# Linear attention and a mixture of experts on one core: keys and values moved behind the queries, into four PSUM banks

**Trace summary.** How to read it: one execution, slowest core, us unless ns; L and a number is a source line. 1 busy time by engine, 2 the same in 40 slices (tenths; PEclk the granted TensorE clock), 3 DMA queues, 4 the chain that set the end, 5 groups by cost and what they waited for, 6 DMA issues and landing times.

```text
span 509.6 us, 9491 instructions
## 1 busy us (share of the span) xinstructions
PE 432.7 (85%) x2591; PEld 350.0 (69%) x2592; DVE 330.3 (65%) x1405; ACT 276.6 (54%) x633; POOL 272.3 (53%) x328
## 2 busy tenths in 40 slices
PE   4876998989898998787998999998999999889500
PEld 4645666576666666565966998995899999779400
DVE  6697797979797887962574325852232227795776
ACT  4453566666565566543643556543455555456824
POOL 4000015555555545556566777767777777767700
PEclk9997999999999999997999999999999999999955
DMA  7872001111111101135742765556567669976373
GB/s 233 275 291 84 2 6 43 48 41 42 41 42 47 42 35 42 47 112 164 207 125 68 218 184 168 176 181 203 150 208 201 194 189 376 314 254 216 118 275 142
DMA packets 41622, 73.92 MB, mean 145 GB/s; under 512 B 8803, under 2 KB 23782, under 8 KB 40422
## 3 DMA queue, kind: packets, MB, share of 16 engines
q1 hardware_dynamic: 32870, 54.48, 34.8%
q0 software_dynamic: 8704, 18.89, 10.2%
HBM read 45.82 MB, written 27.53 MB: 144 GB/s over the span
## 4 chain that ended last, share of the span: by engine, by line
PE 53%; DVE 20%; DMA 12%; issue 5%; SPq 4%; POOL 3%; ACT 2%; DVEq 1%; POOLq 0%; ACTq 0%
PE bank_p L828 10%; PE bank_g L828 10%; PE bank_h L838 10%; PE bank_g L686 5%; PE bank_h L686 4%; DVE st_r L1137 3%; PE bank_t L817 3%; DMA u_rows<-routed_dram 3%; PE bank_p L622 3%; DVE keep L1251 2%; PE bank_t L728 2%; POOL routed_dram L588 2%; DMA keep<-in_L_attn_x 2%; DMA slots_dram<-keep 2%; DVE hid_s L1228 2%
## 5 line engine op out<-in xcount | busy, mean ns | idle before, releaser
L578 POOL DMA_INDIRECT slots_dram<-u_rows,slot_i x128 | 124.6, 974 | 155.7 <-DVE u_rows L1389 76.7
L838 PEld LDWEIGHTS bank_h<-wdn,hid_s 128*128 128x128 f32 x576 | 74.9, 191 | 4.6 <-issue 1.2
L828 PE MATMUL bank_p<-xbT,wgu_slots 128*128 128x256 f32 x288 | 75.1, 384 | 2.7 <-DVE hid_s L1217 2.7
L838 PE MATMUL bank_h<-wdn,hid_s 128*128 x576 | 75.7, 275 | 0.7 <-issue 0.7
L828 PE MATMUL bank_g<-xbT,wgu_slots 128*128 128x256 f32 x288 | 75.2, 384 | 0.7 <-issue 0.7
L828 PEld LDWEIGHTS bank_p<-xbT,wgu_slots 128*128 128x128 f32 x288 | 55.1, 192 | 11.3 <-DVE hid_s L1217 3.8
L1217 DVE TENSOR_TENSOR hid_s<-act_s,bank_p 128x512 f32<-128x512 f32 x36 | 24.7, 687 | 55.1 <-PE bank_p L828 38.1
L828 PEld LDWEIGHTS bank_g<-xbT,wgu_slots 128*128 128x128 f32 x288 | 49.9, 194 | 4.7 <-issue 0.9
L1217 DVE TENSOR_TENSOR hid_s<-q_e,bank_p 128x512 f32<-128x512 f32 x36 | 24.6, 684 | 40.7 <-PE bank_p L828 36.8
L588 POOL DMA_INDIRECT routed_dram<-pk,yi x40 | 39.4, 986 | 15.7 <-issue 8.5
L588 POOL DMA_INDIRECT routed_dram<-pqT,yi x40 | 39.6, 990 | 12.2 <-issue 10.7
(11 more groups left out here) (281 smaller groups left out, 899.8 us busy)
## 6 DMA issues: line engine op xcount, KB each, us to landing
wgu_slots<-wgu_dram SPq DMA_DIRECT2D x72, 256.0 KB
xn<-slots_dram SPq DMA_DIRECT2D x36, 144.0 KB
v<-slots_dram SPq DMA_DIRECT2D x36, 144.0 KB, 2.6
keep<-in_L_attn_x SPq DMA_DIRECT2D x8, 512.0 KB, 3.9
pair_rows<-routed_dram SPq DMA_DIRECT2D x4, 1024.0 KB, 5.8
out_dram<-keep SPq DMA_DIRECT2D x8, 512.0 KB, 7.6
wgu_dram<-keep SPq DMA_DIRECT2D x2, 1024.0 KB, 5.5
slots_dram<-u_rows,slot_i POOLq DMA_INDIRECT x128, 2.3
```

Of the source, the lines that this page charges most:

```text
L578: g.indirect_dma_start(slots_dram, bass.IndirectOffsetOnAxis(ap=slot_i[par][:, c * NT + t:c * NT + t + 1], axis=0), u_row[par][:, t, :], N ...
L828: last = mm(bank[i % 2][:, c * W:(c + 1) * W], w_unit(i)[:, which * INTER + c * P:which * INTER + (c + 1) * P], xbT[:, i % XDEEP, :], star ...
L838: last = mm(bank[:, t * E:(t + 1) * E], hid[:, i % XDEEP, c * W + t * P:c * W + (t + 1) * P], wdn[:, ds(e, 1), c * E:(c + 1) * E].rearrang ...
```

**Timings so far.**

| | before |
|---|---|
| median of 3 runs | 515.21 us (513.06 to 516.83) |
| profiled execution, its own time | 511.31 us |
| span of the profile | 509.6 us |
| TensorE clock granted, mean | 0.959 |
| PE busy | 432.7 us (85%) |
| VectorE (DVE) busy | 330.3 us (65%) |
| ScalarE (ACT) busy | 276.6 us (54%) |
| GpSimd (POOL) busy | 272.3 us (53%) |

**Computes.**

```python
# x: (8, 1024, 128); 16 heads of 8; 8 experts, 2 for each token, inner width 256
qkv = layernorm(x) @ W_qkv + b_qkv                  # q, k, v
pq, pk = elu(q) + 1, elu(k) + 1
kv = einsum('bshd,bshm->bhmd', pk, v)
z  = 1 / (einsum('bshd,bhd->bsh', pq, pk.sum(axis=1)) + 1e-6)
x  = x + layernorm(einsum('bshd,bhmd,bsh->bshm', pq, kv, z))
u  = layernorm(x)                                   # the FFN's own input
p  = softmax((layernorm(u) * ln_scale + ln_bias) @ gate_w.T)
w  = top-2 of p, normed by their sum + 1e-5
x  = x + layernorm(swiglu(u, shared) + sum_e w[:, e] * swiglu(u, expert e))
```

**Change tried.** Keys and values of sequence s+1 are computed right behind its queries, at the end of step s, in three banks of the ring and `bank_p[0]`, instead of at the head of step s+1 in two banks of `bank_p`; `k_e` has four places instead of two. All four attention products of a step are issued in one run, two in `bank_p` and two in the ring; the shared expert's second chunk waits until VectorE has read those two. On VectorE the weights of the gate move from steps 17 to 27 of the main strand to 3 to 7, phi of the queries to 13 and 16, four of the eight x statistics from about 21 to 25 to 32 to 35, the two operations on `r_4` from before `u_rows` to behind it, and four empty places are added there. Every scatter now lets two DMAs be under way, where those of the first five sequences waited for all after each four.

```diff
--- before.py
+++ after.py
@@ -61,19 +61,20 @@
 PHI_NEXT_AT = (20, 23)
 PHI_1_AT = (5, 9, 13, 16, 20)
 THIRD = 0.375
-
-X_STATS_AT = (16, 17, 18, 19, 21, 22, 24, 25)
-PHI_AT = (15, 17, 20, 23, 25, 26, 29)
-WEIGHTS_AT = (17, 19, 22, 23, 24, 25, 27)
-ROUTER_AT = tuple(range(43, 59))
-PRODUCTS_AT = (40, 47, 58, 66)
-SLOTS_AT = (59, 60, 61, 62)
+U_REST = 4
+
+X_STATS_AT = (18, 19, 21, 23, 32, 33, 34, 35)
+PHI_AT = (13, 16, 20, 22, 24, 26, 31)
+WEIGHTS_AT = (3, 4, 5, 6, 7)
+ROUTER_AT = tuple(range(47, 63))
+PRODUCTS_AT = (44, 51, 62, 70)
+SLOTS_AT = (63, 64, 65, 66)
 RANK_AT = 4
 FIRST_XNORM = 4
 STAGES = 7
 LATE = 2
 STRAND = 6
-SPLIT_STEP = 41
+SPLIT_STEP = 45
 SEVENTH = B - 2
 RANKS_OF = {5: SEVENTH, 21: B - 1}
 T_AT = (14, 16)
@@ -176,7 +177,7 @@
         xn = sb("xn", [P, NT, ROW])
         xnT = sb("xnT", [P, S])
         q_e = sb("q_e", [P, 2, 512])
-        k_e = sb("k_e", [P, 2, 2, E])
+        k_e = sb("k_e", [P, 4, 2, E])
         pqT = sb("pqT", [P, S])
         pk = sb("pk", [P, NT, E])
         v1 = sb("v1", [P, NT, ROW])
@@ -368,6 +369,14 @@
 
             return bank_t[1 if is_int(k) and k == B - 1 else 1 - i]
 
+        def kv_bank(f, i):
+
+            return ring[(2 * (f % 2) + 2 + i) % 4] if i < 3 else bank_p[0]
+
+        def attn_bank(s, i):
+
+            return bank_p[i] if i < 2 else ring[(2 * (s % 2) + 2 + i) % 4]
+
         def x_bank(n):
 
             return bank_t[0 if n < N1 else n % 2]
@@ -570,10 +579,7 @@
                 for i in range(2 * NT):
                     t, c = divmod(i, 2)
                     at = k * 2 * NT + i
-                    if (i % LANES if k < FIRST else i) == 0 and at:
-                        for lane in lane_out:
-                            pool.wait_ge(lane, 16 * (at // LANES))
-                    if k >= FIRST and i >= WINDOW:
+                    if at >= WINDOW:
                         pool.wait_ge(lane_out[(at - WINDOW) % LANES], 16 * ((at - WINDOW) // LANES + 1))
                     g.indirect_dma_start(slots_dram, bass.IndirectOffsetOnAxis(ap=slot_i[par][:, c * NT + t:c * NT + t + 1], axis=0),
                                          u_row[par][:, t, :], None).then_inc(lane_out[i % LANES], 16)
@@ -609,18 +615,20 @@
                 mm(bank_h[0][:, 0:NE], ones[:, :], gate_s[:, :], start=True, stop=True)
                 mm(bank_h[0][:, NE:2 * NE], ln_bi_w[:, :], gate_t[:, :], start=True, stop=True).then_inc(setup_ps, 1)
 
-            def attn(k, uses):
-                pe.wait_ge(kvm_sb, of(k, 1, 1))
-                pe.wait_ge(pq_sb, of(k, 2, 2))
-                for i in uses:
-                    if i < 2:
-                        pe.wait_ge(pk_sb, of(k, 4, 4))
-                    else:
-                        pe.wait_ge(att_sb, of(k, 4, i - 1))
+            def attn(k):
+                pe.wait_ge(kvm_sb, k + 1)
+                pe.wait_ge(pq_sb, 2 * k + 2)
+                pe.wait_ge(pk_sb, 4 * k + 4)
+                for i in range(4):
+                    bank = attn_bank(k, i)
+                    if k == 0 and i == 3:
+                        pe.wait_ge(setup_ps, 3)
+                    if i == 3 and has(k - 2):
+                        pe.wait_ge(sy_sb, 2 * (k - 1))
                     for h in range(2):
                         t = 2 * i + h
-                        mm(bank_p[i % 2][:, 256 * h:256 * h + E + HEADS], pqT[:, t * P:(t + 1) * P], kvm[:, :], start=h == 0, stop=False)
-                    sums = bank_p[i % 2][:, :].rearrange("p (h n) -> p h n", h=2)[:, :, E:E + HEADS]
+                        mm(bank[:, 256 * h:256 * h + E + HEADS], pqT[:, t * P:(t + 1) * P], kvm[:, :], start=h == 0, stop=False)
+                    sums = bank[:, :].rearrange("p (h n) -> p h n", h=2)[:, :, E:E + HEADS]
                     mm(sums, ones_bf[:, 0:P], eps_z[:, :, :], start=False, stop=True).then_inc(attn_ps, 1)
 
             def transpose_xn(f):
@@ -657,17 +665,21 @@
                         mm(bank_p[i][:, :], wqkv[:, 0:E], xnT[:, i * 512:(i + 1) * 512], start=False, stop=True).then_inc(q_ps, 1)
 
             def keys_values(f):
+                if f == 1:
+                    pe.wait_ge(setup_ps, 3)
+                if has(f - 2):
+                    pe.wait_ge(shid_sb, 4 * (f - 1))
                 for i in range(4):
-                    if i < 2:
-                        pe.wait_ge(pq_sb, of(f, 2, i + 1))
-                    else:
-                        pe.wait_ge(pk_sb, of(f, 4, i - 1))
+                    if i == 3:
+                        pe.wait_ge(pq_sb, 2 * f + 1)
                     for h in range(2):
                         t = 2 * i + h
-                        o = bank_p[i % 2][:, 256 * h:256 * h + 256]
+                        o = kv_bank(f, i)[:, 256 * h:256 * h + 256]
                         mm(o, ones_bf[:, 0:P], bias_bf[:, E:3 * E], start=True, stop=False)
                         last = mm(o, xnT[:, t * P:(t + 1) * P], wqkv[:, E:3 * E], start=False, stop=True)
                     last.then_inc(kv_ps, 1)
+
+            def key_sums(f):
                 for t in range(NT):
                     if t % 2 == 0:
                         pe.wait_ge(pk_sb, of(f, 4, t // 2 + 1))
@@ -698,7 +710,11 @@
                         pe.wait_ge(ssilu, of(m, 4, 2))
                     gate_up(0, 1)
                 if stage in (2, 5):
+                    if stage == 2 and not late(m):
+                        pe.wait_ge(att_sb, of(m, 4, 7))
                     gate_up(1, 0)
+                    if stage == 2 and not late(m):
+                        pe.wait_ge(att_sb, of(m, 4, 8))
                     if not first:
                         pe.wait_ge(sy_sb, of(m, 2, half))
                     gate_up(1, 1)
@@ -745,19 +761,17 @@
 
                 m = s - 1
                 if has(s):
-                    keys_values(s)
+                    key_sums(s)
                 if has(m):
                     transpose_u(m, 1 - par, range(1))
                 if has(s):
-                    attn(s, range(2))
+                    attn(s)
                 own = has(m) and not late(m)
                 for stage in range(STAGES):
                     if has(s + 1) and stage == XNT_AT:
                         transpose_xn(s + 1)
                     if own:
                         shared(m, 1 - par, stage, range(2) if stage == STAGES - 1 else range(4))
-                    if stage < 2 and has(s):
-                        attn(s, range(stage + 2, stage + 3))
                     if stage == 1 and has(m):
                         transpose_u(m, 1 - par, range(1, 2))
                         logits(m)
@@ -765,6 +779,7 @@
                         ranks(m)
                     if has(s + 1) and stage == Q_AT:
                         queries(s + 1)
+                        keys_values(s + 1)
                     if own and stage == STAGES - 1:
                         shared(m, 1 - par, stage, range(2, 4))
 
@@ -793,6 +808,7 @@
             pe.wait_ge(w_loaded, 16 * 7)
             queries(0)
             gate_sums()
+            keys_values(0)
             pe.wait_ge(sw_loaded, 16 * 3)
             schedule(step)
 
@@ -919,9 +935,9 @@
             def exps_kv(f):
                 for i in range(4):
                     act.wait_ge(kv_ps, of(f, 4, i + 1))
-                    o = bank_p[i % 2][:, :].rearrange("p (h n) -> p h n", h=2)
+                    o = kv_bank(f, i)[:, :].rearrange("p (h n) -> p h n", h=2)
                     A(v1[:, 2 * i:2 * i + 2, 0:E], o[:, :, E:2 * E], ACT.Copy)
-                    A(k_e[:, i % 2, :, :], o[:, :, 0:E], ACT.Exp, bias=minus1[:, 0:1]).then_inc(kv_exp, 1)
+                    A(k_e[:, i, :, :], o[:, :, 0:E], ACT.Exp, bias=minus1[:, 0:1]).then_inc(kv_exp, 1)
 
             def silu_of(n):
                 act.wait_ge(gate_ps, n + 1)
@@ -956,10 +972,9 @@
 
                 if has(s):
                     exps_q(s)
+                    exps_kv(s)
                 if has(s - 2) and not late(s - 2):
                     shared(s - 2, par, STAGES - 1)
-                if has(s):
-                    exps_kv(s)
                 k = s - 1
                 if has(k):
                     u_of(k, 1 - par)
@@ -1200,8 +1215,8 @@
                     yield
                 for i in range(4):
                     dv.wait_ge(kv_exp, of(f, 4, i + 1))
-                    v.scalar_tensor_tensor(out=pk[:, 2 * i:2 * i + 2, :], in0=k_e[:, i % 2, :, :], scalar=1.0,
-                                           in1=bank_p[i % 2][:, :].rearrange("p (h n) -> p h n", h=2)[:, :, 0:E],
+                    v.scalar_tensor_tensor(out=pk[:, 2 * i:2 * i + 2, :], in0=k_e[:, i, :, :], scalar=1.0,
+                                           in1=kv_bank(f, i)[:, :].rearrange("p (h n) -> p h n", h=2)[:, :, 0:E],
                                            op0=ALU.min, op1=ALU.max).then_inc(pk_sb, 1)
                     yield
 
@@ -1232,7 +1247,7 @@
 
                 for i in range(4):
                     dv.wait_ge(attn_ps, of(f, 4, i + 1))
```

(12 more changed lines are left out.)

**Forecast.** The prediction took TensorE's idle 2.7 us per attention step as about the most to gain. It kept 1.2 us per step, 8 us over seven steps: 515.2 - 8 = 507 us, 500 to 514.5 us in 8 of 10 cases.

**After the run.** Run time went down by 3.3%.

The changed kernel takes 498.97 us (median of 10 runs, 494.76 to 502.99), the kernel before 515.29 us over the same runs (513.06 to 517.8). The ratio is 0.967, with a 95% interval of 0.964 to 0.970: 16 to 17 us are gone. Forecast were 507 us, with a range of 500 to 514.5: right in direction, half in size.

The account below looks back on a forecast made before the run.

Parts of the forecast that it names:

- What bounds the step: Attention steps: TensorE is busy nine tenths of a period; its idle 2.7 us per step is about the most order can give.
- Keys and values in four banks behind the queries: Before the key/value products: TensorE's waits for pqT (4.3 us) and pk (0.8 us) both go, about 1.0 us per step.
- Statistics and the `r_4` pair out of VectorE's leading stretch: From residual to u_rows: four x statistics (1.1 us) and r_4 pair (0.3 us) leave, 1.4 us; u transpose about 1.6 us sooner.
- I keep 1.2 us per step, 8 us over seven steps: Whole attention step: of the 1.6 us at the u transpose, part is handed back; 1.2 us per step stay.
- Attention products ahead of the gate product: Before the first shared gate product: two attention products, about 0.8 us each, now stand ahead and hand part back.
- The scatter lies off the path; earlier weights and pauses by twos only add slack: Scatter: its pause of 3.32 us is off the path, so earlier weights and pauses by twos gain no time.
- The strongest way to the other side: Gate products 1.6 us later every step, gained time spent waiting; 1 us lost per step, 522 us; slower by over 1%: 0.13.

**Why the forecast had the direction right and half the size.**

**The cause.** TensorE waits less for VectorE, in one half of the step: from the last `hid_s` product of the shared expert to the next u transpose, which took 13.83 us before and takes 11.45 us after (mean of four steps), while the other half went from 14.92 to 15.04 us. About half of the gain is the four PSUM banks for keys and values, with the four places of `k_e` that go with them. Put alone into the old kernel they take it to 504.63 us, 0.985 (0.980 to 0.989) of its time, about 8 of the 16 us; a step falls from 28.75 to 27.65 us. With two banks, the first key/value products had to wait until VectorE had read the queries out of the same banks (2.2 us in four steps), and the third and fourth block until it had read the first two (0.8 us). The Trainium skill, Perfetto Trace Analysis, Optimization Strategy, says that a gap which repeats over a stretch, on the engine that ought to be full, can mean that there is not enough SBUF or PSUM for the next tile. The trace agrees: these gaps of TensorE, 3.0 us in four steps, are gone with four banks.

The rest is the wait of TensorE in front of the first u transpose, for VectorE's rows of u: 5.6 us in four steps with the four banks alone, 1.3 us in the changed kernel. Two moves shorten it. From a kernel with four banks at 27.6 us per step, moving the x statistics and the two operations on `r_4` behind the rows of u saves 0.54 us while keys and values stay at the head of the step; moving keys and values behind the queries saves 0.20 us while the statistics stay; both together save 1.15 us. That they help each other is read from the steps of one profile each; the ratios, with intervals of about 0.5% to either side, are too coarse to show it. Gathering the four attention products is worth nothing (spread again, the changed kernel is at 0.968 of the old time, against 0.967).

**What bounds the step.** The forecast said TensorE works nine tenths of a step, and that its idle 2.7 us per step are about the most that better order can give. This held: the step became 2.26 us shorter, and TensorE now idles 0.7 us in 26.49 us. But only 1.8 of the 2.26 us came out of idle time; TensorE's busy time fell by 0.4 us as well, with the same number of matmuls, which the bound did not allow for.

**Keys and values in four banks behind the queries, about 1.0 us per step.** The mechanism held: both waits are gone, and the banks alone gave 1.10 us. That the sizes agree is partly luck. The forecast's 4.3 us for pqT hold one wait of 1.9 us in the last period; in ordinary steps the two waits are 0.75 us per step, and the remaining 0.36 us of the gain show in the trace as less busy time. The place behind the queries, to which the forecast gave no term of its own, is worth another 0.2 to 0.6 us per step.

**Statistics and the `r_4` pair out of VectorE's leading stretch, 1.4 us per step.** The mechanism held, the size was too large: 0.54 us without the early keys and values, 0.95 us with them (put back alone, they take the changed kernel from 26.49 to 27.44 us per step and to 0.978 of the old time).

**"I keep 1.2 us per step, 8 us over seven steps".** This step failed. The forecast's own terms, 1.0 and 1.4 us, add up to 2.4 us, and it first cut them to 1.6 us for the u transpose and then, for work handed back, to 1.2 us for the step, on no row. The traces show the u transpose 2.38 us sooner after the last `hid_s` product (13.83 to 11.45 us), and only 0.12 us handed back in the other half (14.92 to 15.04 us). A step kept 2.26 us, not 1.2, and over seven periods the kernel gained 14.2 us, not 8.

**Attention products ahead of the gate product, which should hand time back.** It did so by 0.12 us per step at the most. With two of the four products put back between the shared expert's stages that half takes 14.91 us, as before, and the kernel's time does not change.

**"The scatter lies off the path; earlier weights and pauses by twos only add slack".** True of the old kernel: with both of these alone in it, it takes 1.004 of its time. Not true of the new one: with the late weights and the pauses by fours both put back the changed kernel loses 0.9%, about 5 us, and VectorE waits up to 2.1 us for a scatter to land before it may write the next rows. The sixteen scatters of a sequence with pauses by fours take 27.4 us and more from one sequence's start to the next, which fits into a step of 28.75 us but not into one of 26.5 us. With the early weights they start soon enough to fall behind for five sequences without harm: pauses by fours with early weights give 0.971 of the old time.

**The strongest way to the other side**, gate products 1.6 us later and the kernel at 522 us, did not come: the half step with the gate products grew by 0.12 us.

**Open.** The profiles show 1.9 us more behind the last kvm (VectorE's write of a sequence's key/value sums) than before, 289.4 against 287.5 us. In the eleven profiles of these kernels that stretch takes 285.7 to 290.1 us, so it need not be an effect of the change. The order of phi alone was not tried; by difference it is worth next to nothing: 27.60 us per step with the statistics, keys and values and the attention order put back, against 27.65 us with the four banks alone in the old kernel, where the attention banks and the scatters differ as well. That TensorE's busy time falls together with its pauses was followed in one place only.

**What to carry to other kernels.**

Where TensorE waits for a bank again and again, ask which reader has to empty it; here banks enough brought back 1.1 us per step, somewhat more than the 0.75 us that the trace counts as idle. Do not discount terms that lie one behind the other on the leading stretch without a row for it. Look also for the engine off the path whose work per step is nearly as long as the step (here GpSimd's scatters, 27.4 of 28.75 us): it is the next floor, and it has to be shortened with the rest. Moves that gain little one by one can gain more together, so undo them in pairs too before one is called useless.

**What the runs showed of the hardware and of the profile that was not expected.**

An indirect DMA of the scatter takes GpSimd 1.27 us from one issue to the next, and lands about 2.3 us after its issue. In groups of four with a full stop behind each, that is 6.86 us per group and 27.4 us for sixteen, here two starts of a group before the change:

```profile
117.25 0.96 POOL L578 DMA_INDIRECT slots_dram<-u_rows,slot_i  x1 [2.11 <-DMA slots_dram<-u_rows,slot_i]
...
124.11 0.96 POOL L578 DMA_INDIRECT slots_dram<-u_rows,slot_i  x1 [2.10 <-DMA slots_dram<-u_rows,slot_i]
```

With two under way, GpSimd mostly issues without a longer stop, and the sixteen issues of the second to fifth sequence span 20.2 to 21.5 us instead of 24.4 to 24.9. In the changed kernel's timeline:

```profile
100.30 0.96 POOL L584 DMA_INDIRECT slots_dram<-u_rows,slot_i  x1 [0.32 <-DMA slots_dram<-u_rows,slot_i]
101.56 0.96 POOL L584 DMA_INDIRECT slots_dram<-u_rows,slot_i  x1 [0.30 <-DMA slots_dram<-u_rows,slot_i]
102.84 0.96 POOL L584 DMA_INDIRECT slots_dram<-u_rows,slot_i  x1 [0.32 <-DMA slots_dram<-u_rows,slot_i]
```

The chain of waits of the changed kernel puts 5% of the span on the scatter's DMA, where it would have VectorE wait until 124.17 us for one issued at 121.94 us:

```profile
121.94 2.23 DMA slots_dram<-u_rows,slot_i
124.17 0.01 DVEq L1301
124.17 0.13 DVE pk L1218
```

The code waits there for the sequence before, whose last scatter was issued at 111.84 us. The semaphores are counted up by both sequences, and the profile seems to have taken the last count that came before the wait ended. VectorE's list of waits has no such line in these steps, and with the pauses by fours alone put back, so that the scatters take longer, the time stayed the same (0.971 against 0.967, intervals that overlap): this share of the chain is no cost. In the kernel with the whole scatter side put back, by contrast, the list of waits does have the line, 5.1 us in three places, and there it cost about 5 us of the kernel's time. A DMA in a chain is to be checked against the idle time of the engine that it is said to release.
